# A vision tower on one core: every engine's order laid out per pair of images, with a left-over tile shared by two images, side pixels stored step by step and mean scores by one matrix

### Which function is being tuned?

```python
# 64 images, 196 tokens of width 192, 12 heads of 64
h = tokens(x)                        # five shifted copies, 16x16 patches, layer norm over 3840, linear to 192
q, k, v = heads(layernorm(h) @ w_qkv)
dots = einsum('bhid,bhjd->bhij', q, k) * scale[h]
se   = dots.mean(axis=1)             # mean over the heads
dots = where(eye, -inf, dots)
keep = the 147 largest of 196 in each row of dots
attn = softmax(where(keep, dots, -inf) + se)
h = h + (attn @ v) @ w_out + b_out
h = h + soft_moe(layernorm(h))       # 8 experts x 4 slots
```

### What was edited?

Two images form the unit of order. Each image has nine groups of two full tiles, and the 4 left-over tokens of both images share one tile (48 rows from partition 0, 48 from partition 64), which DVE takes together with the last group of the even image: 37 tiles for two images. PE, ACT and POOL each get one straight list of steps per pair (`pair`; only the beginning of PE's is shown), and the ring of probability tiles grows from 4 to 7.

The means and sums of squares of both layer norms come from ACT's accumulators (`spread1`, `spread2`, `take_tokens`, `take_h2`) and small POOL operations; DVE keeps `slot_max`. Scores are made from q and k by matmuls of 64 rows of contraction, two heads next to each other, with a spread copy of the left-over tokens alone. The mean over heads comes from xn M xn^T with one 192x192 matrix M made at the start (`mean_left`, `mean_scores`). The side pixels lie step by step, so that a matmul's 98 tokens lie next to each other. Left and right sums of squares meet on POOL ahead of two matmuls in place of four. The experts' last bias joins their matrix of weights.

```diff
-TURNS = SLOTN - 1
+C01, C2, LEFT = "tokens 0 to 127", "tokens 128 to 191", "left-over tokens of two images"
+TURNS = 9
+LSLOT = TURNS
+KINDS = [C01, C01, C2] * 3 + [LEFT]
 RING = 4
...
-                        toks = xs_[:, h0:h1, :, i - INNER_STEPS].rearrange("k a b -> k (a b)")
+                        toks = xs_[:, i - INNER_STEPS, h0:h1, :].rearrange("k a b -> k (a b)")
...
             def mean_squares(n):
                 pe.wait_ge(q8_sums, n + 1)
                 for ic in range(2):
                     h0, h1 = ic * (GRID // 2), (ic + 1) * (GRID // 2)
-                    mid = q8[0:KWIN, h0:h1, :].rearrange("k a b -> k (a b)")
-                    side = [t[:, h0:h1, :].rearrange("k a b -> k (a b)") for t in (q8l, q8r)]
-                    for xb, sq in enumerate((side[0], mid[:, 0::2], mid[:, 1::2], side[1])):
-                        last = mm(tok_view[:, ic, DIM + 1:DIM + 2], sq, cnt_sq[:, int(xb in (1, 2)):int(xb in (1, 2)) + 1],
-                                  start=(xb == 0), stop=(xb == 3))
+                    for j, t in enumerate((q_side, q_mid)):
+                        last = mm(tok_view[:, ic, DIM + 1:DIM + 2], t[:, h0:h1, :].rearrange("k a b -> k (a b)"),
+                                  cnt_sq[:, j:j + 1], start=(j == 0), stop=(j == 1))
                 last.then_inc(tok_mm, 1)
...
+            def mean_left(n):
+
+                bank = unit_bank(n, U_G)
+                pe.wait_ge(proj_out, n * UNITS + 1)
+                if n == 0:
+                    pe.wait_ge(m_copied, 1)
+                for cc in range(2):
+                    for kc in range(2):
+                        last = mm(bank[0:KC, cc * TOK:(cc + 1) * TOK], m_qk[:, kc, cc * KC:(cc + 1) * KC], xnT[:, kc, :],
+                                  start=(kc == 0), stop=(kc == 1))
                 last.then_inc(proj_mm, 1)
...
+            def mean_scores(n):
+
+                bank = unit_bank(n, U_SE)
+                pe.wait_ge(proj_out, n * UNITS + U_G + 1)
+                for cc in range(2):
+                    mm(bank[:, 0:TOK], gT[:, cc, 0:128], xnT[:, cc, :], start=(cc == 0), stop=False)
+                mm(bank[:, 0:TOK], id_mean[:], diag_b[:, 0, :], start=False, stop=True)
+                for cc in range(2):
+                    last = mm(bank[0:TOK - 128, TOK:2 * TOK], gT[:, cc, 128:TOK], xnT[:, cc, :], start=(cc == 0), stop=(cc == 1))
+                last.then_inc(proj_mm, 1)
+
...
+            def scores01(b, g):
+
+                q, k = qT[b % 2], kT[b % 2]
+                if g:
+                    pe.wait_ge(x_copied, copied(b, g - 1))
+                elif b:
+                    pe.wait_ge(x_copied, copied(b - 1, TURNS - 1))
+                pe.wait_ge(proj_out, b * UNITS + U_QK + 2 * (g // 3) + 2)
+                for t in range(2):
+                    p, cols = 2 * (g // 3) + t, slice(t * TOK, (t + 1) * TOK)
+                    for s in range(2):
+                        rows = slice(s * DH, (s + 1) * DH)
+                        mm(S[:, s, cols], q[rows, p, 0:128], k[rows, p, :], start=True, stop=False)
+                    for s in range(2):
+                        last = mm(S[:, s, cols], id_b[:], diag_b[:, 0, :], start=False, stop=True)
+                        if t == 1:
+                            last.then_inc(scored, 1)
+
+            @existing
+            def scores2(b, g):
+
+                q, k = qT[b % 2], kT[b % 2]
+                pe.wait_ge(x_copied, copied(b, g - 1))
+                for t in range(2):
+                    p = 2 * (g // 3) + t
+                    for s in range(2):
+                        rows = slice(s * DH, (s + 1) * DH)
+                        mm(S[t * DH:(t + 1) * DH, s, 0:TOK], q[rows, p, 128:RC * DH], k[rows, p, :],
+                           start=True, stop=False)
+                for s in range(2):
+                    last = mm(S[:, s, 0:TOK], id_b[:], diag_b[:, 1, :], start=False, stop=True)
...
+            def scores_left(n):
+
+                bank = left_unit(n)
+                pe.wait_ge(proj_out, n * UNITS + U_SE + 1)
+                pe.wait_ge(q_spread, (n + 1) * 16 * QDMAS)
+                for p in range(PAIRS):
+                    for e in range(2):
+                        mm(bank[e * DH:(e + 1) * DH, 0:TOK], ql[e][:, p * DH:(p + 1) * DH], kT[e][:, p, :],
+                           start=(p == 0), stop=False)
+                mm(bank[:, 0:TOK], id_b[:], diag_b[:, 2, :], start=False, stop=True).then_inc(left_mm, 1)
+
...
+            def pair(b):
+
+                scores01(b, 3)
+                tokens(b + 1, 40, 44)
+                turn_probs(b - 1, 8)
+                tokens(b + 1, 44, 48)
+                attend(b - 1, 2)
+                mean_squares(b + 1)
+                out_proj(b - 1, 0)
+                turn_probs(b, 0)
+                scores2(b, 5)
+                out_proj(b - 1, 1)
+                scores01(b, 6)
+                turn_tokens(b + 1)
+                tokens(b + 2, 0, 4)
+                turn_probs(b, 1)
+                tokens(b + 2, 4, 16)
+                qk(b + 1, 0)
+                turn_probs(b, 2)
+                qk(b + 1, 1)
+                tokens(b + 2, 16, 20)
+                qk(b + 1, 2)
+                tokens(b + 2, 20, 24)
+                qk(b + 1, 3)
+                turn_xf(b - 1)
+                qk(b + 1, 4)
+                turn_probs(b, 3)
+                qk(b + 1, 5)
+                slot_logits(b - 1)
+                turn_probs(b, 4)
+                mean_left(b + 1)
+                scores2(b, 8)
+                mean_scores(b + 1)
+                scores01(b + 1, 0)
+                tokens(b + 2, 24, 28)
+                spread_mean(b + 1)
+                turn_probs(b, 5)
+                scores_left(b + 1)
+                turn_cd(b - 1)
+                vv(b + 1, 0)
...
             def take_tokens(n):
                 act.wait_ge(tok_rstd, n + 1)
                 for ic in range(2):
-                    last = nc.scalar.mul(ys[:, ic, :], tok_view[:, ic, 0:DIM], t_rstd[:, ic:ic + 1])
+                    last = A(ys[:, ic, :], tok_view[:, ic, 0:DIM], ACT.Identity, scale=t_rstd[:, ic:ic + 1],
+                             accum_out=ysum[:, ic:ic + 1])
                 last.then_inc(tok_ys, 1)
 
-            def take_unit(n, par, u):
+            @existing
+            def spread1(n):
+
+                act.wait_ge(tok_h, n + 1)
+                for ic in range(2):
+                    last = A(xn[:, ic, :], h[:, ic, :], ACT.Square, bias=l_nm[:, ic:ic + 1], accum_out=dev1[:, ic:ic + 1])
+                last.then_inc(dev1_done, 1)
+
...
+            @existing
             def take_h2(m):
                 act.wait_ge(out_mm, m + 1)
-                nc.scalar.copy(h2[:].rearrange("p i d -> p (i d)"), MISC[0:TC, 0:2 * DIM]).then_inc(h2_done, 1)
-
+                for ic in range(2):
+                    last = A(h2[:, ic, :], MISC[0:TC, ic * DIM:(ic + 1) * DIM], ACT.Identity, accum_out=hsum[:, ic:ic + 1])
+                last.then_inc(h2_done, 1)
+
+            @existing
+            def spread2(m):
+
+                act.wait_ge(mean2_done, m + 1)
+                for ic in range(2):
+                    last = A(xf[:, ic, :], h2[:, ic, :], ACT.Square, bias=f_nm[:, ic:ic + 1], accum_out=dev2[:, ic:ic + 1])
+                last.then_inc(dev2_done, 1)
+
...
-            def stats1(n):
-                dve.wait_ge(tok_h, n + 1)
-                for ic in range(2):
-                    last = V.bn_stats(bn1[:, ic, :], h[:, ic, :])
-                last.then_inc(bn1_done, 1)
...
+            def select(b, u):
+
+                slots = (u, LSLOT) if u == 8 and b % 2 == 0 else (u,)
+                tiles = [(g, j, slot(b, g) % RING) for g in slots for j in range(tiles_of(g))]
+                k = (b * TURNS + u) % 2
                 steps, top = chain[k], m8[k]
                 done = 0
 
-                dve.wait_ge(x_copied, b * SLOTN + slots[-1] + 1)
...
+                        dve.wait_ge(chain[1 - k], 2 * ROUNDS * (3 if u == 0 and b % 2 else 2))
                         dve.sem_clear(chain[1 - k])
-                    if u == 2 and follows:
-                        if r == 0:
-                            stats1(b + 1)
-                        if r == 1:
-                            aggregate1(b + 1)
-                    if u == 2 and past:
-                        if r == 4:
-                            stats2(b - 1)
-                        if r == 5:
-                            aggregate2(b - 1)
-                    if u == 4 and r == 1 and past:
+                    if u == 6 and r == 0 and b:
                         slot_max(b - 1)
...
+            for t in range(B * TURNS):
+                select(*divmod(t, TURNS))
+            slot_max(B - 1)
...
```

More of the change, by code:

```diff
@@ L241, in tower, with unit_of, left_unit @@
         init_v = sem("init_v")
+        wq_scaled, m_mm, m_copied = sem("wq_scaled"), sem("m_mm"), sem("m_copied")
+        def unit_of(n, u):
```

(264 more changed lines are left out.)

875 lines of the change are left out of this document (408 added, 467 removed).

### What did one profiled run look like?

The page is one execution under the profiler, slowest core; times in us unless marked ns, Lnnn a source line. Parts: engine busy times, 40 slices in busy tenths (PEclk is TensorE's granted clock), DMA queues, the critical chain, the costliest instruction groups (busy, mean ns, idle before and its releaser), DMA issues.

```text
span 5047.1 us, 103003 instructions
## 1 busy us (share of the span) xinstructions
PE 4688.2 (93%) x28684; PEld 3950.2 (78%) x28684; DVE 4873.5 (97%) x25009; ACT 3028.8 (60%) x8460; POOL 2866.8 (57%) x4758
## 2 busy tenths in 40 slices
PE   5899999999999999999999999999999999999995
PEld 4787887887787888887888788878878878878873
DVE  2899999999999999999999999999999999999996
ACT  2466566566566566566566565665665665665653
POOL 2555655655655655655655555556555556556553
PEclk7999999999999999999999999999999999999996
DMA  3111111112112112112112112112211211211100
GB/s 81 24 29 24 27 28 25 27 24 29 27 22 31 27 22 31 27 23 30 27 23 30 27 23 29 28 23 29 29 23 27 30 22 27 31 23 27 29 16 3
DMA packets 322675, 136.39 MB, mean 27 GB/s; under 512 B 222383, under 2 KB 321621, under 8 KB 321877
## 3 DMA queue, kind: packets, MB, share of 16 engines
q1 hardware_dynamic: 322100, 129.80, 17.6%
HBM read 81.53 MB, written 9.63 MB: 18 GB/s over the span
## 4 chain that ended last, share of the span: by engine, by line
DVE 50%; PE 34%; issue 6%; POOL 5%; ACT 4%; SPq 0%; DMA 0%; POOLq 0%; DVEq 0%; ACTq 0%
DVE sc L1199 24%; DVE m L1194 21%; PE TOKB L345 11%; PE PROJ L378 3%; DVE z L1220 3%; PE AVB L456 3%; PE S L429 2%; PE PROJ L398 2%; PE PTB L441 2%; PE S L424 2%; PE PROJ L387 1%; PE PROJ L411 1%; ACT x_side L671 1%; PE TOKB L354 1%; DVE bn L1141 1%
## 5 line engine op out<-in xcount | busy, mean ns | idle before, releaser
L1199 DVE MATCH_REPLACE8 sc<-m,sc 128x196 f32<-128x196 f32 (+1 forms) x7296 | 2438.4, 337 | 0.0
L1194 DVE MAX8 m<-sc 128x8 f32<-128x196 f32 (+1 forms) x7296 | 2206.7, 341 | 48.3 <-ACT xs L728 48.3
L998 POOL TENSOR_TENSOR xs<-xs,se 128x392 f32<-128x392 f32 x576 | 586.5, 1018 | 1051.0 <-ACT xs L728 1051.0
L735 ACT ACTIVATE z<-z,mn 128x196 f32<-128x196 f32 (+1 forms) x1216 | 547.0, 455 | 443.9 <-DVE mn L1220 441.1
L345 PE MATMUL TOKB<-w_tok,x_side 128*98 128x193 f32 x3072 | 673.9, 373 | 0.0
L1005 POOL TENSOR_TENSOR rv<-rs,mone 128x2 f32<-128x2 f32 (+1 forms) x640 | 446.1, 697 | 396.3 <-ACT z L735 396.3
L345 PEld LDWEIGHTS TOKB<-w_tok,x_side 128*98 128x98 f32 x3072 | 649.5, 307 | 4.3
L378 PE MATMUL PROJ<-xnT,w_qkv 96*128 96x196 f32 x3072 | 604.4, 350 | 3.0 <-ACT xnT L698 0.8
L345 PE MATMUL TOKB<-w_tok,xw 128*98 128x193 f32 x3072 | 564.3, 337 | 29.4 <-DVE w_tok L1121 20.0
L1008 POOL TENSOR_SCALAR z<-z,rv 128x196 f32<-128x196 f32 (+1 forms) x1216 | 542.3, 457 | 63.6
L345 PEld LDWEIGHTS TOKB<-w_tok,xw 128*98 128x98 f32 x3072 | 538.2, 254 | 39.8 <-DVE w_tok L1121 20.3
(11 more groups left out here) (164 smaller groups left out, 7809.3 us busy)
## 6 DMA issues: line engine op xcount, KB each, us to landing
xw<-in_x SPq DMA_DIRECT2D x384, 182.0 KB
qz<-qT SPq DMA_DIRECT2D x768, 48.0 KB, 2.1
out_tokens<-o SPq DMA_DIRECT2D x64, 147.0 KB
xw<-in_x SPq DMA_DIRECT2D x384, 7.0 KB
w_tok<-in_wcorner SPq DMA_DIRECT2D x1, 2304.0 KB
ql<-qT SPq DMA_DIRECT2D x128, 6.0 KB, 1.9
w_qkv<-in_wqkv SPq DMA_DIRECT2D x1, 1728.0 KB
xq<-in_wcenter SPq DMA_DIRECT2D x1, 1152.0 KB
```

What stands on the lines that cost most here:

```text
L735: last = A(z[i][0:rows, j, :], z[i][0:rows, j, :], ACT.Exp, bias=mn[i][0:rows, j:j + 1], scale=-1.0, accum_out=rs[i][0:rows, j:j + 1])
L998: ins = P.tensor_tensor(t[:], t[:], m_, ALU.add)
L1194: V.max(top[0:rows, t, :], t_sc[0:rows, j, :]).then_inc(steps, 1)
L1199: V.match_replace(out=t_sc[0:rows, j, :], in_to_replace=top[0:rows, t, :], in_values=t_sc[0:rows, j, :], imm_value=-BIG).then_inc(steps, 1)
```

### How long did it take before?

| what | value |
|---|---|
| time, median of 3 runs | 5019.86 us (5015.44 to 5023.23) |
| profiled execution | 5048.98 us, span 5047.1 us |
| busy in the span: PE, DVE | 4688.2 us (93%), 4873.5 us (97%) |
| busy in the span: ACT, POOL | 3028.8 us (60%), 2866.8 us (57%) |
| chain that ended last | DVE 50%, PE 34%, issue 6%, POOL 5%, ACT 4% |
| DVE busy in the first 100 us, the second 100 us, the last 47 us | 23.57 us, 69.27 us, 3.51 us |
| granted TensorE clock, mean | 0.968 of full speed |

### Faster or slower?

Run time went up by 3.3%.

The changed kernel took 5184.16 us (5183.41 to 5188.89) against 5021.55 us for the kernel before in the same series: 1.0328 times as long, 95% interval 1.031 to 1.0346. It is slower, and lies far outside the range of 4725 to 4870 us. The profiled execution's span is 5181.6 us and its mean granted TensorE clock 0.894, where it was 0.968.

What follows compares the result with a forecast made beforehand. The prediction took DVE to bound the kernel, with PE close behind. From 5020 us it took 123 for fewer tiles, 100 for layer-norm statistics and 10 for the order, giving 4787; it predicted 4785 us, between 4725 and 4870.

Steps and rivals of the forecast that it cites:

- DVE bounds, so its savings are the sum: Whole kernel: DVE, busy 995 of 1000 us mid-run, sets the time, which falls as its work does if PE shortens too.
- what PE gains by side pixels that lie next to each other: PE's matmuls: reading side pixels from neighbouring places helps bring PE to about 66 us an image; not priced separately.
- ACT stays under 75%: ACT's busy share, 624 of 1000 us mid-run before, was to stay under 75%, as was POOL's.
- DVE's own saving: DVE's work: 123 us less from 32 fewer tiles, about 100 us less from layer-norm statistics leaving DVE.
- The price of a round: DVE's rounds over two tiles: 1.19 us each, so six rounds cost 3.57 us a tile.
- The last pass over a tile: DVE's last pass: 0.28 us a tile, within a tile price of 3.85 us.
- The 71.7 us an image that the forecast wrote for DVE: DVE's need per image after the change, about 71.7 us where it was 75.5.
- PE did fall, as forecast: PE's work per image: from about 72 us to about 66, and necessarily below 71.7.
- The counter-case that the prediction named: Half-row score matmuls do not overlap and in-order lists make DVE wait for scores each group: about 5060 us; slower, chance 0.06.
- The new order can only return idle time.: DVE's mid-run idle time, 5 us per 1000: the new order itself returns 20 us at most, counted as 10.

### Why was the prediction wrong?

The forecast was 4785 us, 0.953 of the kernel before; the changed kernel took 5184.16 us, 1.0328 times as long.

**The main cause of the loss.** The side pixels' new layout nearly doubled ACT's side copies, from 4.6 to 8.6 us an image, and in the changed kernel these stand in a loop that sets the period: token matmuls end, the next image is loaded into the one buffer, ACT packs and copies it ahead of other work in its list, PE waits and DVE behind it. With this layout alone undone the changed kernel took 5081.01 us, 1.0053 times the time of before (1.0038 to 1.0068). That is 2.75 of the 3.3 points lost by the ratios, and 103 of 163 us by the times; the two differ because the kernel before varied from 5021.55 to 5054.65 us between series. The same layout put alone into the old kernel cost 7.0%. There the image buffer was free for 47 of 82 us, so the loop is not needed for it: ACT's copies delay the keys in its list, and PE's 24 matmul instructions of the mean scores behind that wait took 5.84 us at a granted clock of 0.72, where they had taken 4.22 us at 1.00.

Of the eight points between the forecast and the measured ratio the layout has 2 to 2.75. The other five remain without it and belong to the steps below.

**"DVE bounds, so its savings are the sum": the step that failed.** The forecast took DVE's share, 995 of 1000 us, as the limit and priced only what left DVE. DVE did need less, but a loop over the load, ACT and PE set the period: the image buffer is held for 59.6 and 68.2 us per pair, with 14.9 and 14.5 us of load and packing behind them, 157 us in all, where two images cost DVE 4744.8/32 = 148 us of busy time. In the kernel before, the buffer was held for about 32 us of an image's 76 and free for 44, and the load hid there. With eleven of twelve load transfers left out of the changed kernel, orders and copies untouched, the time fell from 1.0328 to 0.9884 of before, 5184.16 to 4984.6 us. So a wait on the load, which no engine's busy share shows, was a part of the period.

**The copies' price was left out.** The prediction counted what PE gains by side pixels that lie next to each other, and the gain is real: a weight load from them fell from 307 to 165 ns. It priced nothing for ACT, which writes them: 294 us of copies in the whole run became 553 us. "ACT stays under 75%" was right (66%) and no answer, since the copies stand ahead of the exponentials and the turned tokens in one in-order list.

**DVE's own saving was mis-sized.** Forecast were 223 us less work; DVE's busy time fell by 4873.5 - 4744.8 = 129 us. The price of a round, 1.19 us, was right. The last pass over a tile grew from 353 to 424 ns of busy time on average (429.5 us over 1216, then 501.8 us over 1184). With the side pixels laid out as before in the new order that pass was back at 429 us in all and DVE's busy time at 4672.3 us, 201 us below before. The 71.7 us an image that the forecast wrote for DVE also lies 0.3 us below what its own 223 us leave of 75.5; measured were 74.1 us.

**PE did fall, as forecast, and that was not enough.** Its busy time went from 4688.2 to 4400.9 us, so from 73.3 to 68.8 us an image where about 66 was forecast, though its clock was lower (0.894 against 0.968): in the stretches of PE's waits it was 0.67 to 0.76. Two half-row score matmuls took 0.53 us together, where a full one had taken 0.33 us by itself, so they did overlap in part. The counter-case that the prediction named had two halves. That these matmuls would not overlap was not the cause; that in-order lists make DVE wait came about, though mostly for the slot logits once an image (307 us) and not for the scores of each group (82 us).

**"The new order can only return idle time."** This step of the forecast counted 10 us of gain, from DVE's idle time of 5 us per 1000; that idle time rose to 55. The order itself cost. With the side pixels laid out as before, when the copies were as cheap as before, the new order still stood at 1.0053 and not at the forecast 0.953, with the buffer's gaps of 14 to 15 us as they were and DVE waiting 275 us for the slot logits. Five rearrangements (the slot maximum later in DVE's order; PE's first token matmuls later, with either layout; the next image's steps later on PE, ACT and POOL, with either layout) each made it slower, and put it 5 to 8% above the kernel before. With PE's first token matmuls later the buffer was free for 37 us or more at a time and the time still rose, PE now waiting 312 to 395 us for turned tokens from ACT; so the loop through the buffer is not the order's whole price. What the order would give with all such waits gone, and whether DVE would then limit, stays open: a second image buffer was not tried, nor the short load together with the old side pixels.

### What carries over to other kernels?

A busy share of 99% on one engine says what limits now, not what will limit when that engine gets shorter; before a saving is summed, look for loops through single buffers and add up load, packing and holding time against the period. A layout that is better for the reader has a writer: price the copy on both sides, also where the writer has time to spare, because its list is in order. Whether the layout pays then depends on the order: with the next image's steps later on all three engines, the new side pixels took 5319.57 us and the old ones 5395.23. When steps are reordered, what counts is which step stands behind a wait for the next item's data.

### What was not expected of the hardware?

ScalarE's copies of 1456 float32 elements took 1.41 us with runs of 8 neighbours on both sides, 2.83 us when every write jumped by 784 bytes, and 2.70 us when every read jumped by 64 bytes: about double, whichever side jumps. The Trainium skill, page "SBUF — State Buffer", section "Door 1: The DMA port swizzle (why `[64,N]` ≈ `[32,N]`)", says that consecutive accesses to one 16-byte line are needed for full bandwidth; both runs agree with it, as every jump here leaves such a line. A reader gained from the same layout: TensorE's weight loads from the side pixels took 165 ns where the columns were neighbours and 307 ns where they lay 48 bytes apart.

DVE's last pass, which reads two tiles, usually took 0.35 us, and up to 1.19 us while POOL added two tensors. Between 1500 and 3500 us of the changed kernel 92 of 470 passes took more than 0.45 us. All 92 began while POOL was adding two tensors, and most ended about 0.2 us behind such an addition. Timeline of DVE, then of POOL, in the changed kernel:
```profile
2510.46 0.35 DVE L1476 CUSTOM_DVE_ANT_0 z<-sc,xs 128x196 f32<-128x196 f32 x1
...
2518.48 1.17 DVE L1476 CUSTOM_DVE_ANT_0 z<-sc,xs 128x196 f32<-128x196 f32 x1
```
```profile
2517.30 2.12 POOL L1174 TENSOR_TENSOR xq<-xq 96x392 f32<-96x392 f32 x2 [2.73 <-ACT xq L800]
```

The pass that began at 2518.48 ended soon after POOL's addition did, at 2519.42. The Trainium skill, page "SBUF — State Buffer", section "SBUF: two separate sides", calls the pair of ports of these two engines an exclusive lock, and names a VectorE operation with two SBUF inputs against a GpSimd operation that reads SBUF; the row and the 92 passes agree.
